# A transformer kernel with its prologue merged into the first attention block, its batches written out, and the value product ahead of the scores

### Which function is being tuned?

```python
tp = silu(cond) @ Wt + bt                       # six vectors per batch (four adaptive sites in all)
h = layernorm(x, g1, be1) * (1 + scale) + shift
q, k, v = split(h @ Wqkv + bqkv)                # 16 heads of 32
attn = softmax(q @ k.T * 32**-0.5) @ v
x = x + gate * (attn @ Wproj + bproj)
x = x + gate2 * mlp(norm2(x))                   # first block
x = x + gate3 * where(m, fwd(n) + bwd(n), 0)    # second block, n = where(m, norm3(x), 0)
x = x + gate4 * mlp2(norm4(x))
```

### What does the change do?

`prologue` goes. `attention` loads two adaptive units and the q, k and v units first, makes the first site's vectors and the folded biases, and begins the first block. The other eleven units (the output weights and ten adaptive units) become pieces "a" in the first four heads of batch 0, in place of the "o" and "p" pieces of a batch that doesn't exist. The loop over windows is written out, and the last three value products of a window run in the first slots of the next. In a slot the value product stands ahead of the two transposed scores; a dense piece in a slot with r % 4 == 3 goes first; the scores for the maxima of slots 5 and 6 go last. Cut to its core (the rest renames buffers, recounts semaphores, and shares memory between stages):

```diff
@@ places
-            if h in (0, 4):
-                dense[h, r] = (("o" if h == 0 else "x", r // 4, r % 4), 0, 1)
-            elif h in places and r % 3 < 2 and r // 3 < len(places[h]):
-                dense[h, r] = (places[h][r // 3], r % 3, 2)
+    late_units = [("att", U_PROJ)] + [("ada", u) for u in range(2, 12)]
+    late_places = {h: [("a", d) for d in range(3 * h, min(3 * h + 3, len(late_units)))] for h in range(4)}
+    p_places = {1: [("p", 0), ("p", 1), ("p", 2)], 2: [("p", 3), ("p", 4), ("p", 5)], 3: [("p", 6), ("p", 7)]}
+    STARTS = {1: (3,), 2: (3, 6), 3: (0, 3, 6)}
+        places = {**(p_places if b else late_places), **(later if b + 1 < NB else {})}
+            if (h == 0 and b) or (h == 4 and b + 1 < NB):
+                for r in range(8):
+                    mine[h, r] = (("o" if h == 0 else "x", r // 4, r % 4), 0, 1)
+            elif h in places:
+                for at, task in zip((0, 3) if h == H - 1 else STARTS[len(places[h])], places[h]):
+                    for part in range(2):
+                        mine[h, at + part] = (task, part, 2)
@@ tensor: new pieces
+            def per_batch_columns(out, w, rhs, chunks):
+                for m in chunks:
+                    for kc in range(KC):
+                        mm = nc.tensor.matmul(out[:, m, :], w[:, kc, m * P:(m + 1) * P], rhs[:, kc, :],
+                                              start=(kc == 0), stop=(kc == KC - 1))
+                return mm
+            def late_piece(d, part):
+                kind, u = late_units[d]
+                w = late_stage[d % 2]
+                if part == 0:
+                    pe.wait_ge(late_in[d % 2], 16 * (d // 2 + 1))
+                halves = range(2 * part, 2 * part + 2)
+                if kind == "ada" and u % 3 < 2:
+                    return per_batch_columns(bg_vec[:, 0], w, sil, halves)
+                for kc in halves:
+                    mm = nc.tensor.matmul(bg[0:NB, :], (bv4 if kind == "att" else sil)[:, kc, :], w[:, kc, :],
+                                          start=(kc == 0), stop=(kc == KC - 1))
+                return mm
@@ tensor: window
                         step = max_step(h, r, last)
-                        if step and r != ROW_AT:
+                        late_step = r in (ROW_AT, ROW_AT + 1)
+                        first = r % 4 == LAG and (h, r) in dense[b]
+                        if first:
+                            dense_piece(b, h, r)
+                        if step and not late_step:
                             scores_for_max(b, *step)
-                        scores_for_exp(b, h, 2 * r)
-                        scores_for_exp(b, h, 2 * r + 1)
                         if r >= LAG:
                             use_pair(b, h, r - LAG)
                         elif h:
                             use_pair(b, h - 1, r - LAG + 8)
+                        elif b:
+                            use_pair(b - 1, H - 1, r - LAG + 8)
+                        scores_for_exp(b, h, 2 * r)
+                        scores_for_exp(b, h, 2 * r + 1)
                         if r == ROW_AT and (h + 1 < H or not last):
                             row_of_maxima(b, h + 1)
-                        if step and r == ROW_AT:
+                        if step and late_step:
                             scores_for_max(b, *step)
-                        if (h, r) in dense and not (last and h >= 4):
+                        if (h, r) in dense[b] and not first:
                             dense_piece(b, h, r)
-                for r in range(8 - LAG, 8):
-                    use_pair(b, H - 1, r)
@@ tensor: ahead of the first block (ScalarE and VectorE split the q, k, v units inside it)
+            pe.wait_ge(sil_done, 1)
+            for u in range(2):
+                pe.wait_ge(ada_in[u], 16)
+                mm = per_batch_columns(bg_vec[:, u], ada_first[u], sil, range(KC))
+            mm.then_inc(vec_full, 1)
+            pe.wait_ge(vec_done, 1)
+            for u in range(3):
+                pe.wait_ge(att_in[u], 16)
+                mm = per_batch_columns(fold[:, KC * u:KC * (u + 1)], first_stage[u], t["ln_b"][:, 0, :, 0:NB], range(KC))
+            mm.then_inc(fold_full, 1)
@@ every engine
-            with pe.Fori(0, NB - 1) as b:
-                window(b, False)
-            window(NB - 1, True)
+            for b in range(NB):
+                window(b)
+            for r in range(8 - LAG, 8):
+                use_pair(NB - 1, H - 1, r)
```

More of the change, by code:

```diff
@@ L73 @@
 RING = 4
-LO_SEED = 2
-X1_SEED = 2
 LAG = 3
@@ L302, in sem @@
         return ctx.enter_context(nc.semaphore(name))
-    xt = t["xt"]
-    xr = [sb(f"xr{i}", [P, D], F32) for i in range(4)]
+    wa_hi = sb("wa_hi", [P, N_ATT_UNITS, KC, D], F16)
+    wa_lo = sb("wa_lo", [P, N_ATT_UNITS, KC, D], BF16)
+    xt = [sb(f"xt{u}", [P, TG, D], F32) for u in range(NT)]
+    xr4 = sb("xr", [P, KC, D], F32)
+    xr = [xr4[:, i] for i in range(4)]
+    ada_stage = sb("ada_stage", [P, KC, D], F32)
     stats = sb("stats", [P, NT, TG, 6], F32)
@@ L319, in attention @@
     k_st = [sb(f"k_st{e}", [P, L], F16) for e in range(NST)]
-    p32 = [sb(f"p32_{i}", [P, 2, TILE], F32) for i in range(RING)]
+    p32 = sb("p32", [P, RING, 2, TILE], F32)
     p_lo = [sb(f"p_lo{i}", [P, 2, TILE], F16) for i in range(RING)]
@@ L328, in attention @@
     gate = sb("gate_att", [P, D], F32)
-    gated = [sb(f"gated{i}", [P, D], F32) for i in range(2)]
+    gated2 = sb("gated", [P, 2, D], F32)
+    gated = [gated2[:, i] for i in range(2)]
     waited = sb("waited", [P, 1], F32)
+    seeds = sb("seeds", [P, 16], F32)
     ln_a = sb("ln_a_att", [P, KC], F32)
     qk_bias = sb("qk_bias_att", [P, 2 * KC], F32)
+    condT = sb("condT", [P, KC, NB], F32)
+    sil = sb("sil", [P, KC, NB], F32)
+    vec = sb("vec", [P, 2, KC, NB], F32)
+    one_plus = sb("one_plus", [P, KC, NB], F32)
+    bv4 = sb("bv4", [P, KC, NB], F32)
+    mask_u8 = sb("mask_u8", [P, NB * GPB], U8)
+    ada_rows = sb("ada_rows", [NB, 3, D], F32)
     s_max = [ctx.enter_context(nc.psum_tensor(f"s_max{i}", [P, 2, TILE], F32)) for i in range(2)]
@@ L339, in work @@
+    late_stage = [ada_stage[:], xr4[:]]
+    bias_parts = [gate[0:NB, 0:D // 2].bitcast(BF16), gate[0:NB, D // 2:D].bitcast(BF16), bias3[:]]
     def work(i):
         return s_max[i // 2][:, i % 2, :]
-    places = {1: [("p", 0), ("p", 1), ("p", 2)], 2: [("p", 3), ("p", 4), ("p", 5)], 3: [("p", 6), ("p", 7)],
[6 rows of a table removed]
-    dense = {}
-    order = []
-    for h in range(H):
-        for r in range(8):
-            if h in (0, 4):
-                dense[h, r] = (("o" if h == 0 else "x", r // 4, r % 4), 0, 1)
-            elif h in places and r % 3 < 2 and r // 3 < len(places[h]):
-                dense[h, r] = (places[h][r // 3], r % 3, 2)
-            if (h, r) in dense and dense[h, r][1] == 0:
-                order.append(dense[h, r][0])
@@ L366, in attention @@
-    NBG = len(order)
-    bg_at = {task: n for n, task in enumerate(order)}
-    split_order = [task for task in order if task[0] != "p"]
-    NSP = len(split_order)
-    sp_at = {task: n for n, task in enumerate(split_order)}
-    assert NBG == 48 and NSP == 40
+    later = {5: [("qk", 0, 0), ("qk", 4, 0), ("qk", 0, 1)], 6: [("qk", 4, 1), ("qk", 1, 0), ("qk", 5, 0)],
[5 rows of a table added]
+    late_places = {h: [("a", d) for d in range(3 * h, min(3 * h + 3, len(late_units)))] for h in range(4)}
+    p_places = {1: [("p", 0), ("p", 1), ("p", 2)], 2: [("p", 3), ("p", 4), ("p", 5)], 3: [("p", 6), ("p", 7)]}
@@ new lines, in attention @@
+    STARTS = {1: (3,), 2: (3, 6), 3: (0, 3, 6)}
+    dense, order, bg_at, sp_at = [], [], {}, {}
+    for b in range(NB):
+        places = {**(p_places if b else late_places), **(later if b + 1 < NB else {})}
+        mine = {}
+        for h in range(H):
+            if (h == 0 and b) or (h == 4 and b + 1 < NB):
[5 more added lines that the diff above has]
+                        mine[h, at + part] = (task, part, 2)
+            for r in range(8):
+                if (h, r) in mine and mine[h, r][1] == 0:
+                    task = mine[h, r][0]
+                    bg_at[b, task] = len(order)
+                    order.append((b, task))
+                    if task[0] not in ("p", "a"):
+                        sp_at[b, task] = len(sp_at)
+        dense.append(mine)
@@ new lines, in splits_before @@
+    def splits_before(b):
+        return sum(1 for c, _ in sp_at if c < b)
+    small_in = sem("small_in")
+    rows_in = sem("rows_in")
+    ada_in = [sem(f"ada_in{i}") for i in range(2)]
+    late_in = [sem(f"late_in{i}") for i in range(2)]
+    att_in = [sem(f"att_in{i}") for i in range(3)]
+    sil_done = sem("sil_done")
+    vec_full = sem("vec_full")
+    vec_done = sem("vec_done")
+    fold_full = sem("fold_full")
+    fold_done = sem("fold_done")
+    hi_done = sem("hi_done")
+    lo_done = sem("lo_done")
@@ L375, in attention @@
+    vec_step = sem("vec_step")
+    ada_done = sem("ada_done")
```

(244 more changed lines are left out.)

366 lines of the change are left out of this document (100 added, 266 removed), and 11 rows, old and new, of tables (later, places).

### Where does the old version spend its time?

How to read it: one execution, slowest core, us unless ns; L and a number is a source line. 1 busy time by engine, 2 the same in 40 slices (tenths; PEclk the granted TensorE clock), 3 DMA queues, 4 the chain that set the end, 5 groups by cost and what they waited for, 6 DMA issues and landing times. The chain is left out here.

```text
span 2868.8 us, 52095 instructions
## 1 busy us (share of the span) xinstructions
PE 2649.4 (92%) x19584; PEld 1388.4 (48%) x19584; DVE 1706.0 (59%) x2472; ACT 999.5 (35%) x1727; POOL 1192.5 (42%) x800
## 2 busy tenths in 40 slices
PE   8789899899989899988769999999999999999997
PEld 6444455455545555544424444444444444444443
DVE  2238777687768777788457466444653456533654
ACT  1124655555545655556434112111211112211121
POOL 0106887687768787899720111001210012100310
PEclk7698999999999999999889999999999999999999
DMA  7003100210022100221043100100011000010001
GB/s 266 2 16 107 35 24 24 82 60 24 24 67 66 28 24 24 74 61 29 6 168 127 59 8 24 50 1 8 1 37 38 1 8 8 30 37 1 8 8 66
DMA packets 49900, 124.39 MB, mean 43 GB/s; under 512 B 10268, under 2 KB 10411, under 8 KB 44228
## 3 DMA queue, kind: packets, MB, share of 16 engines
q1 hardware_dynamic: 48616, 120.74, 12.9%
q10 hardware_dynamic: 1024, 0.13, 0.0%
HBM read 74.40 MB, written 21.07 MB: 33 GB/s over the span
## 5 line engine op out<-in xcount | busy, mean ns | idle before, releaser
L895 POOL TENSOR_TENSOR p_lo<-p 128x1024 f16<-128x1024 f32 x448 | 856.8, 1926 | 317.8 <-ACT p L816 317.3
L816 ACT ACTIVATE p<-s_exp 128x512 f32<-128x512 f32 x1024 | 562.3, 595 | 426.5 <-PE s_exp L647 405.4
L972 DVE TENSOR_REDUCE neg_max<-s_max 128x1 bf16<-128x1024 f32 x512 | 617.1, 1217 | 147.7 <-PE s_max L630 140.6
L1285 ACT ACTIVATE fr<-hid,cols 128x512 f32<-128x512 f32 x256 | 176.0, 688 | 967.1 <-PE hid L1235 965.2
L1336 POOL TENSOR_TENSOR frstd<-fvar_eps,minus_half 128x4 f32<-128x4 f32 x25 | 25.5, 1022 | 1073.4 <-DVE fvar_eps L1398 1073.4
L1368 DVE CAST a_hi<-fr 128x512 f16<-128x512 f32 x256 | 123.2, 481 | 565.8 <-ACT fr L1285 563.3
L1235 PE MATMUL hid<-fh_hi,wf_hi 128*128 128x512 f16 x1024 | 388.8, 380 | 6.6 <-DVE fh_lo L1370 6.6
L1235 PE MATMUL hid<-fh_lo,wf_hi 128*128 128x512 bf16 x1024 | 388.8, 380 | 0.0
L1235 PE MATMUL hid<-fh_hi,wf_lo 128*128 128x512 f16 x1024 | 388.6, 380 | 0.0
L1250 PE MATMUL acc<-wf_hi,a_hi 128*128 128x512 f16 x1024 | 388.1, 379 | 0.0
L1250 PE MATMUL acc<-wf_lo,a_hi 128*128 128x512 bf16 x1024 | 388.1, 379 | 0.0
(11 more groups left out here) (181 smaller groups left out, 3209.5 us busy)
## 6 DMA issues: line engine op xcount, KB each, us to landing
stage<-in_ada SPq DMA_DIRECT2D x12, 1024.0 KB, 5.7
xr<-in_x SPq DMA_DIRECT2D x40, 256.0 KB, 3.2
x_dram<-xr SPq DMA_DIRECT2D x40, 256.0 KB, 2.4
fx<-x_dram SPq DMA_DIRECT2D x10, 1024.0 KB, 4.8
fgates<-in_w SPq DMA_DIRECT2D x10, 1024.0 KB, 4.9
xt<-in_x SPq DMA_DIRECT2D x8, 1024.0 KB, 9.1
q_st<-qk_hi SPq DMA_DIRECT2D x128, 64.0 KB, 2.0
k_st<-qk_hi SPq DMA_DIRECT2D x128, 64.0 KB, 2.0
```

What stands on the lines that cost most here:

```text
L816: nc.scalar.activation(p32[r % RING][:, i % 2, :], s_exp[i % 2][:], ACT.Exp, scale=SCALE).then_inc(exp_done, 1)
L895: nc.gpsimd.tensor_tensor(p_lo[r % RING][:].rearrange("p c n -> p (c n)"), flat, flat.bitcast(BF16)[:, 1::2], ALU.subtract).then_inc(lo_po ...
L972: nc.vector.tensor_reduce(neg_max[:, e, i:i + 1], s_max[(SM_USES * h + i) % 2][:], AX_XY, ALU.max, negate=True).then_inc(sm_free, 1)
L1285: nc.scalar.activation(r32[n % 4][:], src, func, bias=bias, scale=scale).then_inc(r32_full, 1)
```

### How fast was the old version?

| | us |
|---|---|
| median of 3 runs (lowest to highest) | 2873.55 (2865.07 to 2874.27) |
| the profiled execution, its own time | 2870.75 |
| its span in the trace | 2868.8 |
| TensorE matmuls busy in the span | 2649.4 (92%) |
| VectorE busy | 1706.0 (59%) |
| GpSimd busy | 1192.5 (42%) |
| ScalarE busy | 999.5 (35%) |

### What did the forecast say?

TensorE was taken to bound the kernel, in the attention half through waits among engines in each slot. Terms 88 + 33 - 12 + 5 = 114 us off took 2873.5 to about 2760 us, between 2715 and 2810.

### Faster or slower?

The edit saved 1.4% of the run time.

The kernel took 2829.42 us (median of 4, 2826.47 to 2835.31) against 2872.55 us before: ratio 0.9857 (95% interval 0.9833 to 0.9882). The forecast was 2760 us, between 2715 and 2810: right in sign, and 69 us too fast.

The account below looks back on a forecast made before the run.

Parts of the forecast that it names:

- The boundaries between batches: Between batches: three needless waits totalling 20.7 us, plus some 4 us drain and refill at each boundary; 33 us off.
- The start: Ahead of the first block: only five units, 80 float32 matmuls, about 18 us; first eviction near 45 us; about 88 us off.
- The late units: Batch 0: 11 units of about 3.6 us gained, transposes and eight projections of a nonexistent batch lost; 12 us on.
- The slot order: Within slots: hides the 15.4 us wait for maxima, but 48.5 us of waits for sums may grow; 5 us off.
- the forecast's warning of the slower side: In 512 slots, score products wait for an older pair's low part, 0.25 us each: 128 us, 2888 us; slower 0.04.

### Why was the forecast right in sign and too large?

The change took 43 us off (2872.55 to 2829.42 us), where 114 were forecast. The main cause of the gain is the earlier start: the first exponential began at 145.6 us in place of 226.4. The main causes of the shortfall are two. The heads with transposes, some of which the new slot order put back to back, took 36 us more, which wasn't in the sum. The first batch's four heads, with the units moved into them, took 27 us more where 12 were counted. The boundaries between batches gave 10 us less than forecast, the start 7 us less, and the remaining heads took 7 us more where the sum had 5 us off for the new slot order.

- **The start: right in size, by errors that partly cancel.** The forecast took 88 us off because only five units, 80 small float32 matmuls, stay ahead of the first block. It was 80.8 us. The matmuls were priced at 18 us, from 129 counts in a trace; but the trace counts each float32 matmul twice (the old prologue's 128 stand as 256 records). They took 34.7 us. The 32 of the first two attention units, in the kernel after:

```profile
22.67 13.82 PE L463 MATMUL pv<-ln_b,o_rows 128*128 128x4 f32 x64 [1.25 <-DVE seeds L1021]
```

  About 9 us of that came back unforeseen: from ScalarE's first work of the block to its first q/k eviction it was 11.4 us in place of 20.5, since the first tile is now normalised while these matmuls run, where TensorE had waited 17.5 us for it before. So the eviction came at 55.15 us, not near 45.

- **The boundaries between batches: mechanism right, a third too large.** 33 us were forecast; the heads at the three boundaries took 56.7 us in place of 79.5, so 22.8. The first two gave about 10 us each, the third 2.4; there the last window stood outside the loop already. The sum also counted the 6.8 us wait on entering the loop. That one saved nothing: in the same place TensorE now waits for a transfer of k.

```profile
128.24 1.87 PE L530 MATMUL s_max<-k_st,q_st 96*128 96x512 f16 x4 [6.94 <-DMA k_st<-qk_lo]
```

- **The late units: the clock was left out.** Eleven units at 3.6 us, less about 28 us of projections and transposes that go, made the 12 us that were counted. The price of 3.6 us was right at the full clock, by luck: it was 16 matmuls at 0.22 us, where a unit has 32 records, and a record takes 0.21 us at the lower clock and 0.115 at the full one. Timeline of TensorE in the kernel after, half a unit at the full clock, half a unit at the lower one, and half a unit of the other kind at the full clock:

```profile
177.32 1.84 PE L463 MATMUL bg<-sil,xr 128*128 128x4 f32 x16
...
200.13 3.41 PE L463 MATMUL bg<-sil,ada_stage 128*128 128x4 f32 x16
...
217.61 1.88 PE L476 MATMUL bg<-xr,sil 128*4 128x512 f32 x4
```

  So a unit takes 3.7 us at the full level and 6.8 at the lower. Over the stretch that the second line opens, with no wait over 0.3 us, the clock was granted at 0.66 on average:

```profile
200.00:232.00 32.00, 31.75 (x234) 20.28 (x234) 19.45 (x31) 8.87 (x17) 16.04 (x11) 0.66 0.32 113
```

  That is, it stood at 1.2 GHz for two thirds of the time and at 2.4 GHz for the rest, with TensorE busy and much of its work in products that load 128 columns of weights for 4 columns of data. Over all four heads, 0.80 on average is about 42 of 105 us at the lower level, against about 3 of 79 us before. Counted from each late piece's start to the next product, the eleven units took 50 us of TensorE where 40 were forecast, and the pieces that went had taken 28, as forecast. That is 10 of the 15 us that were missed; the rest lies in the other products of these heads, which pay for the lower clock too. The four heads took 105.3 us in place of 78.7; with three quarters of the late products left out, 89.1. Why the clock fell isn't shown: with those products left out it was granted at 0.81, hardly more, though TensorE is also idle for 22 of those 89 us. The Trainium skill, "FP8 and Floating Point Precision", section "TensorE Precision Notes", says that true float32 takes four passes through the array. The traces have half of a row unit, two float32 matmuls of 512 columns, in 1.88 us at the full clock, about 0.9 us each, against 2.59 / 12 = 0.216 us for a 16-bit one: they agree.

- **The slot order: left out of the sum but for 5 us, and wrong in its parts.** Undone as a whole (2827.2 us) it changes nothing against 2829.4, but it is made of large parts that cancel. The value product in front of the scores alone cost 54.6 us: where it waits for VectorE's reduced sums, the two score products behind it wait too. TensorE's wait for the sums rose from 40.8 to 76.9 us, and ScalarE's for scores from 478.5 to 565.8. That is close to the forecast's warning of the slower side, only it named the older pair's low part as what would be waited for, and it was mostly the sums. Putting slot 6's maxima last gave back 18 us, and the dense pieces in front, in the slots where the sums are waited for, 34 us more: TensorE does useful work during the wait. Those 34 us are themselves a gain of 61 us by the other dense pieces (2863.8 us with all dense pieces last, 2803.2 with the transposes alone last) less 26 us that the transposes in front cost. The Trainium skill, "TensorE: Matmul & The Clock Gate", section "Step-by-step: what each phase is for", says that matmuls stay in program order and only weight loads are pulled ahead; the scores held up behind a waiting value product agree with it.

- **The transposes: not seen.** A transpose fills each slot of heads 0 and 4, and all use one PSUM tile. In slots 3 and 7 it moved to the front while the one before it stayed at the end of slots 2 and 6, so two follow each other with nothing between, and the second waits for ScalarE's copy and VectorE's low part: 7.0 us in one such head, 2.5 with the transposes last. Around it the clock fell too, to 0.87 over such a head. These six heads took 147.2 us in place of 111.5. With the transposes alone put back last, they took 119.1 us and the kernel 2803.2 us, 26 us better than the change as it stands. So the run shows 28 of the 36 us; the other 8 went only with the whole old slot order (110.3 us). No other edit that was tried on the changed kernel gave back as much.

- **The new places of the dense pieces: not seen.** Heads with one or two pieces now begin them in slot 3, not 0. With the old slot order, putting the pieces back took the kernel from 2827.2 to 2806.7 us, and the 13.4 us of TensorE's waits for VectorE's low part of a pair went. What is left then has the other heads at 911.6 us against 913.7 before: the written-out code itself costs nothing in them.

What stays open is what holds those four heads at 89.1 us with most of the late products left out: the loads of the units, VectorE's small operations behind each, or the clock. Nor was it tried what the new places are worth with the value product in front.

### What carries over to other kernels?

On an engine that runs in order, ask of each wait what stands behind it: a wait costs little when the work that feeds the other engines has been issued ahead of it, and much when it stands in front. When pieces of work share one buffer, look at each neighbouring pair in the new order; a piece that moves to the front of one slot lands directly behind the one at the end of the slot before. And count a group's records against the source's instructions before multiplying by a time, at the clock that the stretch really had.

### What was not expected of the hardware?

A float32 matmul appears as two records in the trace (256 for 128). A busy TensorE did not keep its clock: over heads 0 to 2 of the first batch, with hardly a wait, the grant was 0.66 to 0.82, against 0.90 to 1.00 in the same heads before. Where the clock column reads 1.00 from the start on, up to 54 us of the kernel after, the products don't bear it out: 16-bit matmuls of 512 columns start 0.43 us apart there and 0.216 us right behind it. Four windows written out, in place of a loop body and one window, cost nothing that the other heads show (911.6 us against 913.7).
